# Narrow attention of a decoder kernel: where its projections stand in a step, which engine copies what, and what the causal mask covers

**Profiler page.** One profiled execution on the slowest core, in us unless ns is written; L12 is line 12 of the kernel. 1 busy time (PEld: TensorE's weight loads), 2 busy tenths in 40 slices (PEclk: granted clock), 3 DMA queues, 4 the chain that ended last, 5 costly groups with the idle time before them and its releaser, 6 DMA issues.

```text
span 685.4 us, 12102 instructions
## 1 busy us (share of the span) xinstructions
PE 607.9 (89%) x4082; PEld 420.2 (61%) x4082; DVE 460.7 (67%) x1340; ACT 395.8 (58%) x1215; POOL 177.0 (26%) x227
## 2 busy tenths in 40 slices
PE   6999999999999999999987888896796945699996
PEld 3677776776766767666653555564796934245543
DVE  2979786776888988999873558896421473484502
ACT  3766567677787777766752556664776721133321
POOL 1232020143233424635034134312221301400101
PEclk9999999999999999999996999999898985799999
DMA  9302980000000000000000000922748200100000
GB/s 284 108 1 78 287 251 1 1 0 2 1 1 2 1 2 1 1 1 1 1 1 1 0 2 8 392 107 80 252 132 251 66 16 4 28 0 0 16 0 15
DMA packets 42219, 41.11 MB, mean 60 GB/s; under 512 B 2224, under 2 KB 37424, under 8 KB 41776
## 3 DMA queue, kind: packets, MB, share of 16 engines
q1 hardware_dynamic: 40848, 38.10, 17.5%
q0 software_dynamic: 1024, 2.10, 1.0%
q10 hardware_dynamic: 288, 0.16, 0.1%
HBM read 26.33 MB, written 14.02 MB: 59 GB/s over the span
## 4 chain that ended last, share of the span: by engine, by line
PE 64%; DVE 17%; ACT 7%; issue 6%; POOL 4%; DMA 1%; SPq 1%; POOLq 0%; DVEq 0%; ACTq 0%
PE obank L1067 8%; PE ring L1040 8%; PE ptb L1055 6%; PE ring L992 5%; PE obank L1075 4%; PE misc L1110 4%; ACT arena L722 3%; PE ptb L975 3%; PE ring L963 3%; PE misc L1020 3%; DVE arena L1492 3%; PE misc L1021 2%; PE ring L1085 2%; DVE arena L1509 2%; PE ring L1093 2%
## 5 line engine op out<-in xcount | busy, mean ns | idle before, releaser
L722 ACT ACTIVATE arena<-ring,arena 128x256 f32<-128x256 f32 x256 | 128.9, 519 | 4.3 <-DVE arena L1492 4.2
L1492 DVE TENSOR_REDUCE arena<-ring 128x4 f32<-128x1024 f32 x56 | 68.3, 1219 | 31.6 <-PE ring L1040 31.5
L1509 DVE TENSOR_SCALAR arena<-arena 128x256 f32<-128x256 f32 x256 | 83.7, 371 | 0.0
L1468 DVE COPY arena<-ptb 128x512 f32<-128x512 f32 x128 | 81.8, 680 | 0.0
L1040 PE MATMUL ring<-arena 64*128 64x256 f32 x512 | 73.6, 406 | 0.0
L1067 PE MATMUL obank<-arena 128*64 128x256 f32 x512 | 72.1, 404 | 1.4 <-ACT arena L698 1.2
L1055 PE MATMUL ptb<-ident,arena 128*128 128x128 f32 x512 | 67.6, 275 | 2.2 <-DVE arena L1468 1.8
L1055 PEld LDWEIGHTS ptb<-ident,arena 128*128 128x128 f32 x512 | 59.1, 142 | 6.3 <-issue 2.3
L992 PE MATMUL ring<-arena 128*128 128x512 f32 x128 | 55.8, 592 | 0.0
L1040 PEld LDWEIGHTS ring<-arena 64*128 64x128 f32 x512 | 44.6, 188 | 17.1 <-issue 10.3
L722 ACT ACTIVATION_READ_ACCUMULATOR arena<-ring,arena 128x1 f32 x256 | 52.9, 207 | 0.0
(11 more groups left out here) (274 smaller groups left out, 1221.0 us busy)
## 6 DMA issues: line engine op xcount, KB each, us to landing
arena<-in_M_pack_dram SPq DMA_DIRECT2D x22, 578.0 KB, 4.9
xs<-zero SPq DMA_DIRECT2D x2, 2560.0 KB, 15.7
ys<-zero SPq DMA_DIRECT2D x2, 2560.0 KB, 21.9
arena<-in_F_h_dram SPq DMA_DIRECT2D x2, 1024.0 KB, 12.9
arena<-in_B_wkv_dram SPq DMA_DIRECT2D x1, 1024.0 KB, 10.0
arena<-xs SPq DMA_DIRECT2D x2, 512.0 KB, 4.2
ys<-arena SPq DMA_DIRECT2D x4, 256.0 KB, 2.4
arena<-xs SPq DMA_DIRECT2D x14, 64.0 KB, 3.0
```

Source lines behind the costliest of these rows:

```text
L722: ins = nc.scalar.activation(probs[g % 4][:, c, h, :], ring[:, ring_at["S", g, h] % RING, c * S:(c + 1) * S], ACT.Exp, bias=negmax[:, i, q ...
L1468: nc.vector.tensor_copy(probsT[g % 2][:, :, :, c * P:(c + 1) * P].rearrange("p h k q -> p (h k) q"), ptb[:, c, :].rearrange("p (k q) -> p ...
L1492: ins = nc.vector.tensor_reduce(dst[:, i1, q1, :, :].rearrange("p c h -> p h c"), ring[:, r:r + 2, :].rearrange("p h (c k) -> p h c k", c= ...
L1509: ins = nc.vector.tensor_scalar(a, a, rsum[:, i, q, k // 2, k % 2:k % 2 + 1], None, ALU.mult)
```

**Old kernel.**

| extra | b=0 | b=1 | b=2 | b=3 | place in the step |
|---|---|---|---|---|---|
| CX | wide | wide | wide step 70 (ahead of 4) | wide step 75 (ahead of 9) | ahead of the step |
| QK | -3 | 1 | 5 | 10 | c_first |
| V | -2 | 2 | 6 | 10 | c_first |
| masked keys (POOL) | -1 | 3 | 7 | 11 | |
| OT, OUT | 7 | 11 | 15 | 19 | c_first, c_then |
| X2 | 8 | 12 | 16 | 20 | c_then |
| GATE | 9 | 13 | 17 | 21 | c_then |
| RANK | 10 | 14 | 18 | 22 | c_then |

**Task.**

```python
# inner block of the first layer (x: 4 x 256 x 128)
x = x + _attention(_layernorm(x, ln1_g, ln1_b), Wq, bq, Wk, bk, Wv, bv, Wp, bp)
x = x + _token_moe(_layernorm(x, ln2_g, ln2_b), gate_W, gate_b, exp_W1, exp_b1, exp_W2, exp_b2)
# _attention: hd = 8
att = einsum('bhqd,bhkd->bhqk', q, k) / sqrt(hd)
att = where(tril(ones(T, T)), att, -inf); att = softmax(att)
y = einsum('bhqk,bhkd->bhqd', att, v)
# _token_moe
logits = flat @ gate_W + gate_b
top_v, top_i = top_k(logits, 2); w = softmax(top_v)
out = sum over e of w_full[:, e] * (gelu(flat @ exp_W1[e] + exp_b1[e]) @ exp_W2[e] + exp_b2[e])
```

**Change tried.** Seven edits, all in the narrow part:
1. c_first and c_then are replaced by c_head and c_tail at the same two places of a step, and on ACT the copies of the tail extras stand at the end of the step, behind L629.
2. QK moves from the head to the tail: b = 0 at -2, b = 1 at -1, b = 2 at 6, b = 3 at 10. V stays in the head, at 0, 4, 8, 12. POOL makes the masked keys of b = 1 in step 2 in place of 3; the others stay.
3. CX of b = 2 goes to the head of step 5, that of b = 3 to the tail of step 9; ACT reads both.
4. GATE and RANK move from the tail to the head of the same step.
5. ACT, no longer DVE, reads X2 (with gain and bias), GATE and RANK out of misc. The addition of the gate's bias becomes an SBUF operation of DVE at the head of pick; ranks and counts go to one tile, ranks.
6. In OUT on DVE, the second residual addition (L1343) goes behind the statistics.
7. The mask matmul streams 256 columns in place of 384: only the two diagonal blocks. The block left out (query block 1, key block 0) had zeros.

```diff
-        causal, identb = sb("causal", [P, P + S], BF16), sb("identb", [P, P], BF16)
+        causal, identb = sb("causal", [P, 2 * P], BF16), sb("identb", [P, P], BF16)
...
-                extras[s0 + (19, 20, 22, 19)[b]].append(("CX", b, 0))
+                if b < 2:
+                    extras[s0 + (19, 20)[b]].append(("CX", b, 0))
...
-        c_extras = {s: [] for s in range(FIRST, CSTEPS)}
-        c_dve = {s: [] for s in range(FIRST, CSTEPS)}
+        c_head, c_tail, c_dve = [{s: [] for s in range(FIRST, CSTEPS)} for i in range(3)]
         for b in range(B):
             s0 = NG * b
-            late = int(b < B - 1)
-            c_extras[s0 - 2 - late].append(("QK", b))
-            c_extras[s0 - 2].append(("V", b))
-            c_extras[s0 + NG + CT + 2].append(("OT", b))
-            c_extras[s0 + NG + CT + 2].append(("OUT", b))
-            c_dve[s0 + NG + CT + 3].append(("hat", b))
-        for b in range(B):
-            c_extras[NG * b + NG + CT + 3].append(("X2", b))
-            c_extras[NG * b + NG + CT + 4].append(("GATE", b))
-            c_extras[NG * b + NG + CT + 5].append(("RANK", b))
-        c_first = {s: [e for e in c_extras[s] if e[0] in ("QK", "V", "OT")] for s in c_extras}
-        c_then = {s: [e for e in c_extras[s] if e[0] in ("OUT", "X2", "GATE", "RANK")] for s in c_extras}
+            end = s0 + NG + CT + 2
+            if b >= 2:
+                (c_head[5] if b == 2 else c_tail[9]).append(("CX", b))
+            c_tail[-1 if b == 1 else s0 - 2].append(("QK", b))
+            c_head[s0].append(("V", b))
+            c_head[end].append(("OT", b))
+            c_tail[end].append(("OUT", b))
+            c_dve[end + 1].append(("hat", b))
+            c_tail[end + 1].append(("X2", b))
+            c_head[end + 2].append(("GATE", b))
+            c_head[end + 3].append(("RANK", b))
...
+        KZ_AT = {-1: 0, 2: 1, 7: 2, 11: 3}
...
-                sp.wait_ge(misc_free, misc_at["CX", B - 1, 0] + 1)
+                sp.wait_ge(misc_free, misc_at["CX", B - 1] + 1)
...
+                        elif kind == "OT":
+                            ins = nc.scalar.activation(oTn[:, b % 2, :], misc[:, 0:S], ACT.Identity, bias=col("C_bv"))
+                        elif kind == "CX":
+                            ins = nc.scalar.activation(xn_all[:, b * S:(b + 1) * S], misc[:, 0:S], ACT.Identity, bias=col("C_ln1_b"),
+                                                       scale=col("C_ln1_g"))
+                        elif kind == "X2":
+                            ins = nc.scalar.activation(xn_all[:, b * S:(b + 1) * S], misc[:, 0:S], ACT.Identity, bias=col("C_ln2_b"),
+                                                       scale=col("C_ln2_g"))
+                        elif kind == "RANK":
+                            n = (CB + b % 2) * E
+                            ins = nc.scalar.copy(ranks[:, 0:n], misc[:, 0:n])
                         else:
-                            ins = nc.scalar.activation(oTn[:, b % 2, :], misc[:, 0:S], ACT.Identity, bias=col("C_bv"))
+                            ins = nc.scalar.copy(logits[:, CB * b:CB * b + CB, :], misc[:, 0:CB * E].rearrange("p (c e) -> p c e", c=CB))
                         ins.then_inc(misc_free, 1)
+
+                def narrow_step(s):
+                    from_narrow(c_head[s])
...
+                    from_narrow(c_tail[s])
...
-                    nc.tensor.matmul(ring[:, r, 0:SW], identb[:, :], causal[:, :], start=True, stop=False, skip_group_check=True)
+                    nc.tensor.matmul(ring[:, r, :].rearrange("p (k q) -> p k q", q=S)[:, :, 0:P], identb[:, :], causal[:, :], start=True,
+                                     stop=False, skip_group_check=True)
...
+                        elif kind == "CX":
+                            if c == 0:
+                                pe.wait_ge(c_hat_ready, b + 1)
+                            ins = nc.tensor.transpose(out, xhat[:, c, :], ident[:, :])
...
+                    dve.wait_ge(misc_free, copied)
+                    t_ch.step(nc.vector.tensor_tensor(logits[:, js, :], logits[:, js, :], rowb("M_gb", CB), ALU.add))
...
-                    ins = nc.vector.tensor_tensor(here[:, :, :], misc[:, 0:CB * E].rearrange("p (c e) -> p c e", c=CB),
-                                                  iof[:, E:2 * E].unsqueeze(1).broadcast_to([P, CB, E]), ALU.add)
-                    if b % 2:
-                        ins = nc.vector.tensor_copy(counts[:, :], misc[:, CB * E:(CB + 1) * E])
-                    ins.then_inc(misc_free, 1)
                     dve.wait_ge(misc_free, free)
+                    t_ch.step(nc.vector.tensor_tensor(here[:, :, :], ranks[:, 0:CB * E].rearrange("p (c e) -> p c e", c=CB),
+                                                      iof[:, E:2 * E].unsqueeze(1).broadcast_to([P, CB, E]), ALU.add))
...
-                            nc.vector.tensor_tensor(xb, x1[:, b % 2, :, :], xb, ALU.add)
...
-                        elif kind == "X2":
-                            nc.vector.tensor_scalar(xn_all[:, b * S:(b + 1) * S], misc[:, 0:S], col("C_ln2_g"), col("C_ln2_b"), ALU.mult,
-                                                    ALU.add).then_inc(misc_free, 1)
-                        elif kind == "GATE":
-                            nc.vector.tensor_tensor(logits[:, CB * b:CB * b + CB, :], misc[:, 0:CB * E].rearrange("p (c e) -> p c e", c=CB),
-                                                    rowb("M_gb", CB), ALU.add).then_inc(misc_free, 1)
-                            dve.wait_ge(misc_free, misc_at[e] + 1)
-                            pick(b)
+                            nc.vector.tensor_tensor(xb, x1[:, b % 2, :, :], xb, ALU.add)
+                    for kind, b in c_head[s]:
...
+                            pick(b, misc_at[kind, b] + 1)
...
-                    if -1 <= s < NGR - 1 and (s + 1) % NG == 0:
-                        b = (s + 1) // NG
+                    if s in KZ_AT:
+                        b = KZ_AT[s]
```

**Predicted.** Narrow steps were taken as bound by a 5.04 us loop through products, minima, exponentials and masks, the expert part by PE. Savings of 7.45 less 2.5 gave 4.95 us, so 685.0 us, range 678.5 to 691.

**Effect.**

| | before | after |
|---|---|---|
| median of the runs | 689.75 us (20 runs, 684.41 to 693.57) | 685.01 us (20 runs, 679.81 to 690.27) |
| profiled execution: run, span, mean granted clock | 687.62, 685.4 us, 0.950 | 683.15, 681.3 us, 0.953 |
| narrow products of step 0; values' products of step 16 | 368.17; 469.25 | 365.87; 460.62 |
| first products of tile 17's output | 528.22 | 523.73 |

The account below looks back on a forecast made before the run.

Parts of the forecast that it names:

- wide end, start of step 0: End of wide part: QK of b = 0 costs 0.4, QK of b = 1 fills PE idle time; 0.4 saved net.
- steps 0, 1: Start of narrow part: QK of b = 1 leaves step 1's head, saving 0.9.
- steps 3, 4: Narrow steps 3 and 4: earlier masked keys of b = 1 end PE's wait for POOL, 2.1, and restore clock, 0.7.
- steps 6, 7: Narrow steps 6 and 7: QK in step 6's tail takes longer than OUT there, costing 0.4.
- step 8: Narrow step 8: CX leaves and ACT, not DVE, reads X2; step falls from 6.46 to 5.4, saving 1.05.
- steps 10, 11: Narrow steps 10 and 11: V and QK leave step 10's head, so the first scatter starts earlier; saving 1.4.
- step 12: Narrow step 12: a shorter stall ahead of it spares the half clock; saving 0.65.
- hold for RANK of b = 3: Expert part, step 22: GATE's copy waits in ACT's queue behind table loads and Gelus, RANK holds PE; costing 2.5.
- rival C: Expert part: the clock falls in the new 2.5 us hold, costing up to 1.6; 686.6 us; chance 0.2.
- A: Expert part: the tail costs nothing, since pick isn't late or PE's backlog is made good; 682.5 us; chance 0.25.
- B: Expert part: GATE and RANK of b = 2 and 3, four extras, each hold PE, costing 10; 692.5 us; chance 0.12.
- D: Narrow part gains little because something never late, as the first experts' weights, takes over; 689 us; chance 0.08.

Follow-up runs that it names:

- e5: Kernel after with the causal mask written over 384 columns again; 684.64 us, ratio 0.9952 to the kernel before.
- e3: Kernel after with POOL's masked keys of b = 1 back in step 3; 689.61 us, ratio 1.001 to the kernel before.
- e4: Kernel before with only POOL's masked keys of b = 1 moved to step 2; 684.95 us, ratio 0.9949 to the kernel before.
- e1: Kernel after, for b = 2 and 3: GATE and RANK back in the tail, DVE reading X2, GATE, RANK; 682.48 us, ratio 0.9908.
- e11: Kernel before with only the moves of V and of QK of b = 0; 687.5 us, ratio 0.9982 to the kernel before.
- e7: Kernel after with SyncE issuing the stores ahead of most second-half loads; 677.57 us, ratio 0.9834 to the kernel before.
- e6: Kernel after with the edits of both e1 and e2; 683.44 us, ratio 0.99 to the kernel before.
- e8: Kernel after with the edits of e1 and SyncE's order of e7; 676.15 us, ratio 0.9805 to the kernel before.
- e9: Kernel after with QK of b = 1 back at the head of step 1; 686.42 us, ratio 0.9959 to the kernel before.
- e2: Kernel after with the work needing the Exp table moved from tile 4 to tile 8; 684.0 us, ratio 0.9935 to the kernel before.

**Why the prediction came out, and what in it was wrong.**

The time was 685.0 forecast and measured, but the terms did not all hold; several errors cancelled. Savings in us, from the two profiled executions, over the starts of the products; what stands above step 3 varies by some us from execution to execution, as said above:

| term | forecast | measured |
|---|---|---|
| wide end, start of step 0 | 0.4 | 2.30 |
| steps 0, 1 (QK out of the head 0.9, masks) | 0.9 | 1.47 |
| step 2 | masks only | -0.82 (the clock) |
| steps 3, 4 | 2.8 | 3.27 |
| step 5 | 0.65 | 0.70 |
| steps 6, 7 | -0.4 | -0.43 |
| step 8 | 1.05 | 0.64 |
| step 9 | -0.2 | -0.16 |
| steps 10, 11 | 1.4 | 2.08 |
| step 12 | 0.65 | -0.18 |
| steps 13 to 15 | -0.3 | -0.24 |
| masks, over all steps | 0.5 | in the above; 0.5 by e5 |
| **to the values' products of step 16** | **7.45** | **8.63** |
| steps 16, 17 to the first tile | 0 | -1.12 |
| to X2 of b = 3 | 0 | -0.26 |
| hold for RANK of b = 3 | -2.5 | -2.72 |
| clock behind it | 0 (rival C: up to -1.6) | -1.33 |
| gap at tile 20 | 0 | +1.29 |
| **at tile 21** | **4.95** | **4.49** |
| from there to the end | 0 | -0.39 |
| **span** | **4.95** | **4.10** |

**Right, by mechanism and size.** The masked keys: the stall went and the clock with it; e3 and e4 show it from both sides. QK in and out of head and tail (steps 5, 6, 7, 9) within 0.2 us. The hold in step 22: forecast RANK at 2.5 us later, for the reason that the row of L618 shows, and e1 takes exactly it away. Of the signs named, some came out smaller: steps 0 to 15 became 101.08 - 94.75 = 6.33 us shorter and not 6.5 to 7.5, and step 8 takes 5.82, not 5.4; steps 10 and 11 take 12.19, better than 12.9. The Trainium skill's rule on ACT's queue, that it is strictly first in, first out (page TensorE: Matmul & The Clock Gate, "Architectural detail: the array is 16x 32x32, not 1x 128x128"), agrees with that row.

**The wide end: a term of the sum mis-sized, 0.4 for 2.3.** Two steps of its working failed. "QK of b = 0 moves from -3 to -2, where V was: 1.06 in place of V's 0.65" gave -0.4; it counted what came to step -2 and not what had left step -3, and by the rows of e11 the two cancel (V's 0.65 is in no row either: the earlier trace rows have 0.71). And "may spare the clock" was put down to QK of b = 1 and taken at 0.8 (0.4 net of the other); e11 shows 1.9 us of clock without QK of b = 1. Of the 2.30 here 0.14 lies ahead of the moves (344.85, and 344.71 after), 0.21 is the shorter masks (21.37 in e11, 21.16 after), and the rest, 1.95, is more than the 1 us that the moves give in the mean: this execution was a lucky one.

**Step 12: -0.18 for 0.65.** Its products are at full clock, as forecast, but the step is no shorter. The timeline of DVE, around the products at 436.69, shows why:

```profile
435.26 2.33 DVE L1363 TENSOR_TENSOR arena<-y,x_res 128x256 f32<-128x256 f32 x1
437.63 0.49 DVE L1365 BATCH_NORM_STATS2 st<-arena 128x6 f32<-128x128 f32 x2
438.15 0.25 DVE L1368 BATCH_NORM_AGGREGATE arena<-st 128x2 f32<-128x6 f32 x2
438.31 0.39 DVE L1370 TENSOR_TENSOR x_res<-arena,x_res 128x256 f32<-128x256 f32 x1
438.62 0.42 DVE L1327 TENSOR_REDUCE arena<-ring 128x2 f32<-128x256 f32 x1
```

The addition that meets POOL's masked keys ends 0.29 us behind them in both kernels, and the minima wait for what OUT still has to do. They start 438.62 - 436.69 = 1.93 behind the products, 1.43 before (447.17 - 445.74), and 1.00 in the undisturbed step 13 of either kernel. At least 0.31 of the 0.50 more (438.62 - 438.31) is L1370, the second addition, which edit 6 put behind the statistics; before, it was the one that ran beside POOL. So the step of the forecast that failed is that the whole excess of step 12 was clock: before, 0.43 us of it was late minima, and this grew to 0.93 where the clock's part went. That edit 6 is to blame is read from the order of the rows; no run takes it back alone. Steps 10 to 12 together save 1.90 where 2.05 was forecast: what is gained in one is partly spent in the next.

**Step 8: 0.64 for 1.05.** The wait for DVE's reading is gone, but X2's transposes still wait 0.89 us for hat ahead of two masks. The forecast knew this wait and under-counted it.

**Steps 16 and 17.** Not in the sum. GATE's hold on ACT's copy of X2 is not what costs: in e7, with step 16 at full clock, it makes the step 5.58 us in place of 4.83, and step 17 gives back 1.19, because GATE has left its end (467.76 to 468.82 here, 474.08 to 476.33 before). The other 1.56 of the 7.14 us is half clock. It isn't the hold's doing: the half clock starts ahead of it (460.62), and e1, e6 and e8, which have no such hold, still take 5.53, 6.16 and 6.15. Of the four kernels with the order of before one has it in step 16 (e4: 5.42; the others 4.83 or 4.84), of the nine with the new one seven; only e7 and e9 (5.58 both) show the hold alone. These are too few executions to say that the new order brings it.

**Rival C came true with the forecast.** Behind the hold the products take 2.05 and 1.55 us in place of 1.06. From one tile's output to the next it takes 3.3 to 3.5 us in the five profiled kernels that have the hold (after, e3, e5, e7, e9); the neighbours take 1.9 to 2.0. I gave it 0.2 beside the forecast; with rows of both kinds of wait at hand it should have been part of it.

**Rivals A, B and D.** A fell: the tail costs 2.72 + 1.33 = 4.05 us, of which the shorter gap at tile 20 gives back 1.29. B fell: one of the four extras, RANK of b = 3, holds the expert tiles for 2.5 us, and GATE's hold in step 17 is paid back. D fell: the narrow part gained 8.6 us.

**What the sum left out** is tile 15's wait for SyncE, though the trace of before has it, the 6.07 us at 528.22. The gap changed by 1.29 us in favour of the change, which paid for the clock behind the hold. That the sum came out at 4.95 against 4.49 is luck in good part: +1.9 at the wide end, +1.3 at tile 20, +0.7 in steps 10 and 11 and +0.6 in steps 0 and 1, against -1.1 in steps 16 and 17, -1.3 behind the hold, and -0.8 in step 2 and again in step 12. So is the agreement of the medians to the tenth of a us: the interval of the ratio alone is 1.7 us to either side.

**What to carry to other kernels.**

Where an engine waits for a queue, ask what else the waiting place costs: the wait of 2.13 us had another 0.8 behind it in clock, the one of 2.56 had 1.3. When work leaves a step, count what leaves as carefully as what comes, and look for what ran for free under a stall that you remove. And before pricing a change in one part, look for a later place that paces the whole: here one engine's addition waited for stores that stood in a queue behind loads nobody needed yet, and reordering that queue was worth 6.3 us in the kernel before and 6.5 in the kernel after, where the whole change gave about 5.

**What the runs showed of the hardware.**

The spread of the runs goes with the clock. Of the 20 runs of the kernel after, the three with a mean granted clock of 0.943 had spans of 686.1 to 686.9 us, the three with 0.960 had 678.1 to 678.4: 8 us over 0.017 of clock, more than the change's gain. Steps that no clock disturbs repeat to 0.02 us from kernel to kernel (4.98 or 4.99 for step 4 in the kernel after, in e1, e2, e7 and e9), so a term of half a microsecond can be read from two traces where 20 runs can't show it.

An SBUF addition of DVE takes 0.42 us (L1363 at 413.56 takes 0.43) and 2.33 us while POOL makes the masked keys (435.26 above); before, L1343 at 443.81 took 2.73 beside POOL's keys, and 0.42 at 420.22. I had no such price in the sum. The addition at 435.26 starts with POOL's two operations (2.04 us from 435.26 on) and ends 0.29 us behind them; the one at 443.81 starts 0.40 ahead of POOL's (444.21) and also ends 0.29 behind them. The Trainium skill, SBUF — State Buffer, "Who interferes with whom", has DVE and POOL share one pair of ports under an exclusive lock, for which a DVE instruction with two SBUF inputs contends with a POOL instruction that reads SBUF. These rows agree, and have DVE wait through both of POOL's.
